# Dealing out the TensorE-picked blocks of a graph kernel by a higher level, the last one 16 steps before the stage's end

**Trace summary.** The page is one execution under the profiler, slowest core; times in us unless marked ns, Lnnn a source line. Parts: engine busy times, 40 slices in busy tenths (PEclk is TensorE's granted clock), DMA queues, the critical chain, the costliest instruction groups (busy, mean ns, idle before and its releaser), DMA issues. The chain is left out here.

```text
span 3727.4 us, 76107 instructions
## 1 busy us (share of the span) xinstructions
PE 3007.4 (81%) x18088; PEld 2223.5 (60%) x18148; DVE 2975.2 (80%) x7157; ACT 2695.5 (72%) x8044; POOL 2663.6 (71%) x2786
## 2 busy tenths in 40 slices
PE   6556687557789977787888888888888888888887
PEld 6435465345566643445666666666666666666666
DVE  6569998787888767776888888888888888888885
ACT  4555566455666667666888888888888888888883
POOL 0777777877777767755777777777777777777771
PEclk9999999998555589878999999999999999999996
DMA  4333344233333311113111111111111111111111
GB/s 111 70 65 81 80 104 86 56 63 63 60 68 71 63 35 25 28 27 75 29 29 26 29 29 26 29 29 26 29 29 26 29 29 26 29 28 26 29 26 22
DMA packets 308798, 168.50 MB, mean 45 GB/s; under 512 B 154256, under 2 KB 300120, under 8 KB 308584
## 3 DMA queue, kind: packets, MB, share of 16 engines
q1 hardware_dynamic: 220520, 120.87, 13.0%
q0 software_dynamic: 88064, 45.26, 9.7%
HBM read 133.33 MB, written 32.55 MB: 45 GB/s over the span
## 5 line engine op out<-in xcount | busy, mean ns | idle before, releaser
L877 POOL DMA_INDIRECT gat<-nodes,gidx x1568 | 1480.4, 944 | 523.0 <-issue 455.1
L1402 PE MATMUL ps_w<-w2s,hT 128*128 128x256 f32 x6272 | 1423.9, 380 | 3.8 <-DVE prod L2014 3.8
L1402 PEld LDWEIGHTS ps_w<-w2s,hT 128*128 128x128 f32 x6272 | 1194.2, 190 | 205.9 <-issue 4.4
L864 POOL DMA_INDIRECT gat<-msgs,sh_sb x592 | 581.9, 983 | 283.7 <-issue 177.4
L864 POOL DMA_INDIRECT red<-msgs,sh_sb x592 | 595.7, 1006 | 182.9 <-issue 176.2
L2020 DVE TENSOR_REDUCE red<-prod 128x192 f32<-128x1536 f32 x392 | 683.0, 1742 | 0.2
L1088 ACT ACTIVATE hT<-ps_h 128x512 f32<-128x512 f32 x784 | 425.6, 594 | 248.0 <-PE ps_h L1391 222.8
L1108 ACT ACTIVATE junk<-iota_sb,nrel 128x128 f32<-128x128 f32 x1568 | 496.9, 392 | 0.1
L975 ACT ACTIVATE comb<-ps_w,wgt 128x32 f32<-128x32 f32 x1184 | 240.7, 289 | 255.0 <-PE ps_w L1196 252.4
L1099 ACT ACTIVATE coef<-gat,sh_sb 128x32 f32<-128x32 f32 x1568 | 417.3, 344 | 0.0
L995 ACT ACTIVATE same<-sh_sb 128x256 f32<-128x256 f32 x888 | 379.1, 514 | 7.1 <-DVE sh_sb L1700 6.5
(11 more groups left out here) (225 smaller groups left out, 4077.6 us busy)
## 6 DMA issues: line engine op xcount, KB each, us to landing
hT<-rel_rows SPq DMA_DIRECT2D x296, 128.0 KB
hs<-es_split SPq DMA_DIRECT2D x294, 96.0 KB
gat<-nodes,gidx POOLq DMA_INDIRECT x1568, 2.4
msgs<-comb SPq DMA_DIRECT2D x296, 64.0 KB
gat<-msgs,sh_sb POOLq DMA_INDIRECT x592
red<-msgs,sh_sb POOLq DMA_INDIRECT x592
es_split<-es_b SPq DMA_DIRECT2D x147, 64.0 KB
es_sb<-es SPq DMA_DIRECT2D x49, 128.0 KB
```

What stands on the lines that cost most here:

```text
L864: nc.gpsimd.indirect_dma_start(out=pulled[q][:, t, :], out_offset=None, in_=msgs[g], in_offset=bass.IndirectOffsetOnAxis(ap=pull_i[g % 2][ ...
L877: nc.gpsimd.indirect_dma_start(out=gat[:, q, t, :], out_offset=None, in_=table, in_offset=bass.IndirectOffsetOnAxis(ap=gidx[:, q, t:t + 1] ...
L1402: last = nc.tensor.matmul(ps_w[:, at, t % 2 * HID:(t % 2 + 1) * HID], hT[:, k % 2, c, t * P:(t + 1) * P], w2s[:, c, :], start=(c == 0), st ...
```

**Starting point.**

- median of 3 runs: 3737.91 us (3737.07 to 3740.35)
- profiled execution: 3729.11 us, span 3727.4 us
- granted TensorE clock, mean: 0.923
- busy over the span: PE 81%, DVE 80%, ACT 72%, POOL 71%
- pulls of stage one (GpSimd): 592 + 592 gathers, 595.7 + 581.9 us busy
- gathers of stage two: 1568, 1480.4 us busy

**Computes.**

```python
def layer0(features, row, col, edge_weight):          # row = src, col = dst (sorted)
    gathered = features[col] * edge_weight[:, None]
    return segment_sum(gathered, row, 12500)

x = layernorm(x + layer0(x, src, dst, edge_weight))

def layer1(x, edge_src, edge_dst, sh, scalars, w1, w2):
    h = relu(scalars @ (w1 / sqrt(8))) * sqrt(2)
    w = (h @ (w2 / sqrt(256))).reshape(E, 4, 8, 8)
    ...                                                # products of x[edge_src], sh and w
    return segment_sum(edge_features, edge_dst, N) / sqrt(E / N)

x = layernorm(x + layer1(x, src, dst, edge_attr_4, edge_attr_8, w1, w2))
```

**Patch.** The first accepted level must now, beside placing all 96 picks, put the last of them on a step below 296 - 16 = 280. A higher level gives each step more room, so that sort tasks of the picked groups and picks are dealt out to earlier steps. `HSTEP`, `HTAKES` and what is computed from them (`TURN`, the order of the adds) follow. Nothing else differs.

```diff
 STAGES = ("join", "rowsum", "mean", "centre", "square", "sqsum", "root", "recip", "scale")
-LEVEL = next(v for v in (4.0 + 0.05 * n for n in range(80)) if len(hybrid_steps(v)[1]) == HB)
+LEVEL = next(v for v in (4.0 + 0.05 * n for n in range(80)) if len(hybrid_steps(v)[1]) == HB and hybrid_steps(v)[1][-1] < NA - 2 * PULLS)
 HSTEP, HTAKES = hybrid_steps(LEVEL)
```

**Predicted.** It took GpSimd's queue of pulls to bound stage one: 23 us off the end plus 5 us of ring waits minus 9 us of new stalls, net 19 us, giving 3719 us, between 3704 and 3742.

**Effect.** About level: a run takes 0.20% more time than it did.

The changed kernel took 3746.71 us as median of 15 runs (3736.94 to 3751.62), the kernel before 3736.51 us beside it (3730.96 to 3747.5). The ratio is 1.0020, with a 95% interval of 1.0011 to 1.0028: slower by 4 to 10 us, where 19 us less were forecast. The profiled execution of the changed kernel took 3741.58 us. What the program now uses are level 6.05 instead of 5.80, picks on steps 135 to 277 instead of 144 to 290, and ends of the two picked sorts on steps 131 and 208 instead of 139 and 219; all of it follows from the line that was changed.

The account below looks back on a forecast made before the run.

Parts of the forecast that it names:

- The end: Stage one's end: without picks the last matmuls follow the last pull by about 5 us instead of 28, saving 23 us.
- the lead of eight steps: Stage one: the ring lets GpSimd's pulls run eight steps ahead of the matmuls, which is lost time at the end.
- The 5 us of ring waits near the end: Near stage one's end: some 5 us that GpSimd waits for room in its ring would go too.
- The 5.2 us that the prediction calls a longest wait: Stage one: GpSimd's longest wait for TensorE, put at 5.2 us, as a sign of almost no other idle time.
- GpSimd bounds stage one: Stage one: GpSimd's queue of pulls, gathers 1.24 us apart with almost no other idle time, sets 5.0 us a step.
- The 9 us of new stalls: From 350 to 1300 us, where moved picks and earlier sorts go: 9 us of new stalls on the pulls.
- The prediction's own other side: At group boundaries VectorE and half-speed TensorE fall behind; stalls of 40 us or more, 3752 us; slower, chance 0.15.
- the ring's slack: From 350 to 1300 us: GpSimd's lead of up to eight steps takes most of the moved work's cost, leaving 9 us.

**Why the prediction was wrong.**

(A step is one block of stage one that GpSimd pulls from memory; a pick is a block that TensorE, ScalarE and VectorE do beside a step.) The main cause: the picks that were moved forward cost at least as much where they now stand as they had cost at the end, and the sorts that had to be moved with them made stage one's first half longer. In the two traces, one execution each, the last 15 steps, where eleven picks are gone, are 25.3 us shorter, and steps 168 to 228, where 30 instead of 21 picks stand, are 28.2 us longer; with +0.5, +9.5 and -12.0 us between them that makes +0.9 us. What remains is +10.0 us before step 168. Two kernels made from the one before part the two: with the earlier sorts alone and the picks where they were, steps 168 to 228 took 308.3 us, as before the change, and the kernel 1.0028 (1.0015 to 1.0041) of the time before, 10 us more; with the earlier picks alone these steps took 347.5 us and the kernel 30 us more. The whole change took 1.0020 (1.0011 to 1.0028), about 7 us more.

**The end, right.** The prediction said that without picks the last 16 steps would work off the lead of eight steps, and that 23 us would leave the path. The last matmuls follow the last gather by 2.5 instead of 27.8 us, and the last 15 steps of matmuls take 53.1 instead of 78.4 us, 3.5 us a step. The 5 us of ring waits near the end, which should have gone too, were mostly not there: from 1400 us on GpSimd waited for the one-hot matmuls for 4.6 us before and 2.7 after. (The 5.2 us that the prediction calls a longest wait are the sum of nine, the longest of 1.7.)

**GpSimd bounds stage one: the step that failed.** The prediction took from a queue without gaps that a step costs GpSimd's 5.0 us, with picks beneath it free as long as the ring holds. Between steps 168 and 228 that isn't so. At half clock (1.2 of 2.4 GHz; 98% of this stretch before, 88% in the changed kernel) a step with a pick takes 7.0 us on average in the changed kernel and one without 4.3; in a run of picks the adds stand 7.50 us apart. The kernel before had 21 picks there, at 6.6 us, and 39 steps without, at 4.4, which gives 5.15 us a step, just at GpSimd's pace: the gaps were absent because the two sides were in balance, not because one had room. Nine more picks at about 3 us each are the 28 us. From step 232 on, at full clock for the most part, a pick on every step fits in 5.0 to 5.2 us, GpSimd's own pace. The adds of successive steps in VectorE's timeline of the changed kernel:

```profile
1425.49 0.41 DVE L1730 TENSOR_TENSOR big<-ps_a,big 128x256 f32 x1
...
1430.36 0.41 DVE L1730 TENSOR_TENSOR big<-ps_a,big 128x256 f32 x1
...
1434.83 0.41 DVE L1730 TENSOR_TENSOR big<-ps_a,big 128x256 f32 x1
...
1440.41 0.41 DVE L1730 TENSOR_TENSOR big<-ps_a,big 128x256 f32 x1
```

They are 4.5 to 5.6 us apart. So the picks were taken from steps of 5.2 us and put onto steps of 7.5. The clock is not the whole difference: up to step 228 each step also makes a block of messages for the last group, which is eight more matmuls on TensorE (1.86 us at half clock), and a share of that group's sort on VectorE, and from there on none. Steps with a pick behind step 228 that fell wholly in half clock took 6.06 us in the changed kernel (one step) and 5.9 to 6.1 with two 128x512 matmuls of each pick left out (five steps), against 5.0 at full clock (23 steps). So, as an estimate, about 1 us of the 2.5 goes with the clock and the rest with the work that the step has beside the pick; these are a few steps of single executions, and no run changed one of the two alone.

**The 9 us of new stalls: mis-sized by four.** The pulls are 39 us late at the last group's start. The prediction's own other side (stalls of 40 us or more, 3752 us) named the size and the place. It was taken for the less likely case because of the ring's slack; the ring of eight gives none at a group's start, where the kernel before had a lead of three to four steps and pulls can't begin before the sort is done and the messages are stored.

**The stall itself isn't the cause.** With the last group's sort and messages ready by step 222 instead of 228, that wait fell from 37.2 to 0.3 us, GpSimd waited 61.9 us for the ring instead, and the kernel took 1.0017 (1.0003 to 1.0030), as long as with the stall. The side of the matmuls needs its 340 us for these 60 steps in any case.

**Which engine sets those 340 us is not settled; VectorE alone does not.** With three of a pick's four comparisons on VectorE left out, VectorE was busy 235.4 instead of 262.1 us in these 60 steps, they took 335.2 us instead of 337.4, and the adds of a run of picks stood 7.50 us apart as before. TensorE is not ruled out: in a run of picks its records fill 15.00 of 15.00 us, and both attempts to spare it missed. With three of a pick's four one-hot matmuls left out the steps took 340.4 us, but the four run side by side and one alone takes as long (1.06 against 1.08 us). With two of its three 128x512 matmuls left out they took 335.2 us and the adds of a run of picks stood 7.38 instead of 7.50 us apart, since the matmuls behind them wait for four copies on ScalarE and start 2.9 us after the pick's first matmuls in both kernels. So TensorE's own sequence and the hand-over to ScalarE are nearly level there. A kernel that really takes work off TensorE in these steps, one with another order of the hand-overs, or one whose clock stays full, wasn't tried.

**The sorts.** Between 267 and 641 us the changed kernel does 58 compare-exchanges of the picked sort instead of 51 (line, count, busy us, mean ns), before and then changed:

```profile
L1793 DVE COPY_PREDICATED x<-x 128x128 f32<-128x128 int32 x51 | 18.0, 353 | 0.0
...
L1790 DVE COPY x<-x 128x128 f32<-128x128 f32 x51 | 12.1, 238 | 0.0
```

```profile
L1793 DVE COPY_PREDICATED x<-x 128x128 f32<-128x128 int32 x58 | 20.5, 353 | 0.0
...
L1790 DVE COPY x<-x 128x128 f32<-128x128 f32 x58 | 13.9, 239 | 0.0
```

The six operations of one (a comparison, the keys' minimum and maximum, a copy, two predicated copies) take 1.8 us, so this is 13 us more of VectorE, which from 267 to 441 us was busy 162 of 174 us already. Steps 32 to 104 became 6.6 us longer, and most of that seems to come through GpSimd (no run tests it by itself): in the pulls of steps 64 to 104 the gaps between gathers are the same 48.8 us, while the gathers themselves are busy 165.1 us instead of 159.2. Windows before the picked sorts begin and beside them, before and then changed (the fifth busy time is GpSimd's):

```profile
200.00:250.00 50.00, 31.59 (x174) 22.43 (x174) 29.98 (x115) 31.97 (x88) 37.80 (x41) 1.00 0.38 74
700.00:750.00 50.00, 28.13 (x152) 20.67 (x151) 33.50 (x145) 24.84 (x70) 39.81 (x34) 1.00 0.29 57
```

```profile
700.00:750.00 50.00, 23.02 (x126) 16.51 (x125) 37.97 (x169) 21.40 (x60) 41.17 (x30) 1.00 0.27 55
```

By these rows (busy time over count) a gather takes 0.92 us without picked sorts beside it, 1.17 with them before, and 1.37 in the changed kernel, which does 30 instead of 34 in the 50 us. A window of 50 us is short for this: from 641 to 900 us the mean is 1.14 us before and 1.12 in the changed kernel, so beside the picked sorts gathers take longer in both, but not more so in one. The mean hides that most gathers still take 0.94 us and a few take several times that, with the operations of a compare-exchange (L1789 to L1796) running on VectorE. One of the changed kernel:

```profile
702.96 3.33 POOL L864 DMA_INDIRECT gat<-msgs,sh_sb  x1 [0.30 <-issue]
...
704.94 0.43 DVE L1793 COPY_PREDICATED x<-x 128x128 f32<-128x128 int32 x1
```

The Trainium skill (SBUF — State Buffer, section "SBUF: two separate sides") says that while VectorE runs a copy of fp32 between SBUF tiles GpSimd is locked out of a port that they share and can't write its descriptors. By that rule the trace agrees in direction: its figure, 620 ns that become 3100 beside a copy, is a step like that of the single gather from 0.94 to 3.33 us, while the mean over many short operations rises far less. Which of the six operations does it no run shows.

**What to carry over.**

A queue without gaps doesn't prove that the engines beside it have room: compare the pace of both sides, step by step, at the clock that the stretch is granted, and price a piece of work where it will stand, not where it stands now. Work taken off a stage's end is a gain only if the place that it goes to is idle on every engine of its chain; here a pick cost 2.3 us at the end (25.3 us for eleven) and 3.1 us where it went (28.2 us for nine). A run that leaves work out tests an engine only if the trace shows that the engine was then less busy. And when one wait grows by just the time that was lost, take the wait away by itself before calling it the cause.

**What the hardware showed beside this.**

With two of the three 128x512 matmuls of each pick left out TensorE got a lower clock. The granted clock of the profiled execution, of the changed kernel and of this one:

```profile
core 0: 3739.8 us, clock 0.916
```

```profile
core 0: 3745.7 us, clock 0.897
```

Over all executions the changed kernel had 0.908 to 0.916 (15) and this one 0.882 to 0.897 (four), and the records at half clock rose from 630 us to 776. With three comparisons of each pick on VectorE left out the clock stayed (0.908 to 0.918 in ten, 624 us). With three one-hot matmuls left out, which left TensorE as busy as it was, the clock was 0.906 to 0.912 in ten executions, hardly another one, though the traced one has 701 us at half clock. The Trainium skill (TensorE: Matmul & The Clock Gate, section "What's actually happening") says that the throttled state is the default and that activity releases it. By that rule the first of these comparisons agrees in direction.

A clock of 1.00 in a window can also mean that nothing was recorded. The clock's records begin at 909 us in the kernel before and at 865 in the changed one, and rows of earlier windows show 1.00. The one-hot matmuls of the kernel before (minimum, median and maximum in ns, then first and last start) just before and just after the first record:

```profile
L1227 PE MATMUL ps_a<-sh_sb,red x8: 634/634/634, 906.5 to 907.0; 128*32 128x256 f32 x8
L1227 PE MATMUL ps_d<-sh_sb,red x8: 379/391/403, 909.8 to 910.0; 128*32 128x256 f32 x8
```

In every 100 us from 100 to 900 us their median is 634 ns, as it is from 1150 to 1200 us at 0.50; from 1384 to 1478 us at 1.00 it is 391. So TensorE ran at half clock up to about 909 us too, in the window from 350 to 400 us as in the one from 1150 to 1200, and the mean clock of a profile and the sums of half clock above leave that time out: with it the 630 and 776 us would be some 1496 and 1669. Full clock first came at 909 us before the change, at 865 in the changed kernel and at 994 with the earlier picks alone, whose mean of 0.926 looks like the best of all.
